# Two programs of a two-block kernel joined into one, and most matmuls of zeros left out

**Trace summary.** The page is one execution under the profiler, slowest core; times in us unless marked ns, Lnnn a source line. Parts: engine busy times, 40 slices in busy tenths (PEclk is TensorE's granted clock), DMA queues, the critical chain, the costliest instruction groups (busy, mean ns, idle before and its releaser), DMA issues.

```text
span 416.6 us, 8580 instructions; the slowest of 8 cores (413.2 to 416.6 us)
## 1 busy us (share of the span) xinstructions
PE 350.0 (84%) x3029; PEld 252.5 (61%) x3029; DVE 272.3 (65%) x680; ACT 258.5 (62%) x628; POOL 190.5 (46%) x222
## 2 busy tenths in 40 slices
PE   7287979989999999886578689989998878989996
PEld 2164646656766665654345456777886556668894
DVE  4222754546767657666779987974369999866365
ACT  1111624445686678783355778999555789998843
POOL 0331634353336525442178576364336678475330
PEclk9587986999999999999679999999999999999999
DMA  6301022102000720000022002032010031011001
GB/s 122 112 16 62 24 79 61 65 16 77 3 1 2 215 77 0 2 0 0 13 90 64 2 1 66 9 109 73 2 50 27 13 103 40 2 39 25 18 2 50
DMA packets 16565, 18.03 MB, mean 43 GB/s; under 512 B 3730, under 2 KB 13196, under 8 KB 16524
## 3 DMA queue, kind: packets, MB, share of 16 engines
q1 hardware_dynamic: 16524, 17.49, 14.9%
HBM read 7.46 MB, written 0.52 MB: 19 GB/s over the span
## 4 chain that ended last, share of the span: by engine, by line
PE 22%; POOL 9%; DVE 8%; issue 7%; ACT 4%; DMA 1%; POOLq 0%; ACTq 0%
POOL l_qk L2153 4%; PE bank L1899 4%; ACT l_probs L2252 3%; PE bank L1851 3%; PE bank L1836 2%; PE bank L1799 2%; PE bank L1814 2%; PE bank L1910 2%; POOL l_probs L2169 2%; DVE l_ra L2006 2%; DVE l_ss L2015 1%; PE bank L1725 1%; POOL l_qk L2162 1%; DVE l_rb L2010 1%; DVE l_mx L2040 1%
## 5 line engine op out<-in xcount | busy, mean ns | idle before, releaser
L2252 ACT ACTIVATE l_probs<-bank,l_negm,l_rn 128x128 f32<-128x128 f32 x128 | 56.8, 463 | 5.8 <-DVE l_negm L2044 5.6
L2153 POOL TENSOR_TENSOR l_qk<-l_ra,l_rb 128x512 f32<-128x512 f32 x32 | 40.9, 1284 | 19.3 <-DVE l_rb L2010 19.3
L127 PE MATMUL bank<-still 128*128 128x512 bf16 x131 | 45.3, 433 | 5.2 <-PEq L118 4.0
L2169 POOL TENSOR_TENSOR l_probs<-l_probs,l_rec 128x512 f32<-128x512 f32 x32 | 33.6, 1061 | 33.7 <-DVE l_rec L2052 33.7
L741 POOL TENSOR_SCALAR_AFFINE_SELECT a_probs<-a_probs 128x512 f32<-128x512 f32 x48 | 29.8, 637 | 38.4 <-ACT a_probs L817 38.3
L658 DVE TENSOR_REDUCE a_negm<-bank 128x2 fp32r<-128x512 f32 (+1 forms) x48 | 32.2, 687 | 21.5 <-PE bank L408 14.4
L1725 PE MATMUL bank<-l_wsplit,l_hsplit 128*128 128x512 f32 x96 | 30.7, 434 | 10.6 <-DVE l_rb L2010 8.4
L817 ACT ACTIVATE a_probs<-bank 128x512 f32<-128x512 f32 x48 | 27.0, 594 | 13.4 <-PE bank L452 13.2
L2040 DVE TENSOR_REDUCE l_mx<-bank 128x4 f32<-128x512 f32 x32 | 21.8, 680 | 10.0 <-PE bank L1799 9.9
L1725 PEld LDWEIGHTS bank<-l_wsplit,l_hsplit 128*128 128x128 f32 x96 | 16.6, 197 | 18.4 <-DVE l_rb L2010 12.2
L2252 ACT ACTIVATION_READ_ACCUMULATOR l_probs<-bank,l_negm,l_rn 128x1 f32 x128 | 26.8, 210 | 0.0
(11 more groups left out here) (270 smaller groups left out, 935.9 us busy)
## 6 DMA issues: line engine op xcount, KB each, us to landing
l_hv<-l_hsplit SPq DMA_DIRECT2D x8, 256.0 KB, 2.4
l_ve<-l_v SPq DMA_DIRECT2D x8, 256.0 KB, 3.2
a_k_dense<-a_qk_halves SPq DMA_DIRECT2D x12, 128.0 KB
a_q_apart<-a_qk_halves SPq DMA_DIRECT2D x48, 32.0 KB
l_wqkv<-in_wqkv SPq DMA_DIRECT2D x2, 768.0 KB, 4.9
l_hs<-l_h SPq DMA_DIRECT2D x8, 128.0 KB, 2.0
l_ve<-l_v SPq DMA_DIRECT2D x8, 128.0 KB, 3.1
l_w<-in_w SPq DMA_DIRECT2D x2, 341.0 KB, 5.5
```

Source lines behind the costliest of these rows:

```text
L127: g.nc.tensor.matmul(bank[:, :], g.still[:, 0:P], g.still[:, :], start=True, stop=True)
L2153: nc.gpsimd.tensor_tensor(qk[:, p, c, :, :], ra[:, c % 2, :, :], rb[:, c % 2, :, :], ALU.add).then_inc(s_sum, 1)
L2169: nc.gpsimd.tensor_tensor(probs[:, c, :, :], probs[:, c, :, :], rec[:, p, c, :].unsqueeze(2).to_broadcast([P, PAIRS, P]), ALU.mult).then_i ...
L2252: last = nc.scalar.activation(probs[:, c, k, :], sbank[c % 2][:, k * P:(k + 1) * P], ACT.Exp, bias=negm[:, p, c, k:k + 1], scale=rn[:, p, ...
```

**Timings so far.**

| | before |
|---|---|
| time, median of 3 runs | 418.53 us (416.83 to 423.74) |
| profiled execution, its own time | 419.69 us |
| its span on the slowest core | 416.6 us |
| TensorE matmuls (PE), busy | 350.0 us, 84%, 3029 instructions |
| VectorE (DVE), busy | 272.3 us, 65% |
| ScalarE (ACT), busy | 258.5 us, 62% |
| GpSimd (POOL), busy | 190.5 us, 46% |
| matmuls of zeros (line 127) | 131, 45.3 us of PE's busy time |
| mean granted TensorE clock, that core | 0.949 |

**Reference program.**

```python
# x: (32, 256, 128) f32; two blocks, each of two modulated parts
h = layernorm(x) * (1 + ca) + sa
x = x + ga * L0_attn(h)      # 16 heads of 8, rotary, causal window of 128
h = layernorm(x) * (1 + cb) + sb
x = x + gb * L0_ffn(h)       # top-1 of 8 experts
h = layernorm(x) * (1 + ca1) + sa1
x = x + ga1 * L1_attn(h)     # a gated linear recurrence along the sequence
h = layernorm(x) * (1 + cb1) + sb1
x = x + gb1 * L1_ffn(h)      # two layers of local attention (8 heads of 64, window 64) and gated MLP
return x
```

**Change tried.** Both programs become one: the three parts give their stages to one `in_turn` per engine, with places over the whole kernel, so that stages of the local part may stand between stages of the first part. There is no meeting of the engines and no clearing of semaphores; the local part counts on from what the first part left in the same semaphores (`since`). Its tiles lie over those of block 0's attention and experts (`OVER_MIDDLE` columns apart from the recurrence's tiles), so its first stages wait until the experts are done; the banks are dealt anew, with waits on the recurrence's last reader of each. All orders are new, that of the first loads too. Of the 131 matmuls of zeros nine are left.

```diff
-        m = block1_local_weights(g, ctx)
-        before_local(g, m)
-        recycle(g)
-        block1_local(g, m)
-
-
-def recycle(g):
-
-    with g.nc.Block() as block:
-        @block.gpsimd
-        def _(pool):
-            g.nc.clear_and_free_semaphores(g.taken)
-    g.taken.clear()
+        all_stages(g, ctx)
...
-            (load(0), 0, (0,)),
-            (load(1), 0, (1,)),
-            (load(2), 0, (2,)),
...
-            (load(8), 0, (9,)),
...
+            (load(0), 0, (1,)),
+            (load(1), 0, (2,)),
+            (load(2), 0, (5,)),
...
+            (load(8), 0, (0,)),
...
-            (stay_warm, 0, (0, 1, 2, 3, 4, 5, 6, 7, 8, 9, 10, 11, 12, 13, 14, 15, 16, 18, 19, 20, 21, 22, 24, 25, 26, 27, 29, 30, 31, 32, 34, 37, 40, 43, 44, 45, 48, 49, 50, 52, 53, 56, 57, 59, 72, 74, 75, 76, 79, 84, 85, 86, 89, 90, 92, 105, 112, 114, 117, 122, 124, 126, 127, 128, 134, 143, 152, 161, 171, 177, 223, 242, 267, 283, 286, 288, 290, 291, 293, 295, 296, 298, 301, 302, 305, 306, 313, 315, 320, 321, 322, 327, 328, 330, 333, 337, 338, 339, 341, 342, 343, 344, 345, 348, 349, 351, 354, 359, 360, 364, 365,)),
+            (stay_warm, 0, (20, 21, 31, 40, 119, 121, 207, 224, 257,)),
...
+def all_stages(g, ctx):
+
+    m = block1_local_weights(g, ctx)
+    r = block0_experts_weights(g, ctx)
+    a, f, l = Names(), Names(), Names()
+    with ExitStack() as early:
+        middle(g, early, r, m, a, f, l)
+        block0_attention(g, early, r, a)
+    block1_local(g, ctx, m, a, f, l)
+    block = ctx.enter_context(g.nc.Block())
...
+    @block.tensor
+    def _(pe):
+        in_turn(*a.tensor(pe), *f.tensor(pe), *l.tensor(pe))
...
+    def since(eng, sem, b, per=1, part=None):
+
+        if b >= 0:
+            eng.wait_ge(sem, begun[sem] + b * per + (per if part is None else part))
...
-        pbank, trbank, sbank, ptbank, obank, ybank = (g.bank[0], g.bank[2]), g.bank[4], g.bank[5:7], g.bank[1], g.bank[3], g.bank[7]
...
+    pbank, trbank, sbank, ptbank, obank, ybank = (g.bank[1], g.bank[2]), g.bank[4], g.bank[5:7], g.bank[7], g.bank[0], g.bank[3]
...
-                (stay_warm, 0, (0, 1, 2, 4, 5, 9, 12, 17, 26, 33, 38, 39, 41, 43, 44, 45, 46, 47, 48, 49,)),
...
+        def normalise(b, p):
+            if b == 0:
+                after(dve, f.experts_done, B - 1)
+            after(dve, f.std_ready, b)
+            since(dve, s_xT, b - 2)
```

More of the change, by code:

```diff
@@ L970, in middle @@
     yr = sb("yr", [P, 2, S])
+    w1 = sb("w1", [P, E0, HID0])
+    own = sb("own", [E0, HT0, P], BF16)
+    xhat = sb("xhat", [P, 2, T, D])
+    hT = sb("hT", [P, 2, S])
+    xc = sb("xc", [P, 2, S])
+    sq = sb("sq", [P, 2, S])
+    var = sb("var", [P, 2, T])
+    rstd = sb("rstd", [P, 2, T])
+    xn = sb("xn", [P, 2, S])
+    top = sb("top", [P, 2, T])
+    pick = sb("pick", [P, 2, T, E0])
+    first = sb("first", [P, 2, T])
+    hot = sb("hot", [P, 2, T, E0], BF16)
+    hotT = sb("hotT", [E0, B, S])
+    hotTb = sb("hotTb", [E0, B, S], BF16)
+    h1 = sb("h1", [P, 2, HT0, S])
+    hm = sb("hm", [P, 2, HT0, S])
+    y = sb("y", [P, 2, S])
     biasps, ready_d, lam, rate, prep = (sem(n) for n in "biasps ready lam rate prep".split())
@@ new lines, in vector @@
+            (add, 0, (92, 110, 127, 148,)),
+            (stats, 0, (93, 111, 128, 149,)),
+            (gates_normalise, 0, (100, 115, 130, 150,)),
+            (gates_clip, 0, (104, 121, 137, 155,)),
+            (gates_scale, 0, (106, 125, 141, 159,)),
+            (lin_bias, 0, (113, 131, 144, 163,)),
+            (gate_input, 0, (129, 138, 160, 173,)),
+            (bound, 0, (134, 145, 157, 174,)),
+            (recur, 0, (135, 146, 164, 178,)),
+            (out_residual, 0, (140, 153, 168, 181,)),
@@ new lines, in middle, with _ @@
+    f.experts_read, f.norm_read, f.lin_read, f.gates_read, f.norm2_read, f.down_read = s_add, r_xn, r_xrg, r_tanh, o_xm, o_yr
+    f.pe_signals = {"biasps": biasps}
+    f.dve_signals = {"xhat": s_xhat, "xn": s_xn}
+    f.act_signals = {"gelu": s_gelu, "hT": s_hT, "sq": s_sq, "var": s_var}
+    f.pool_signals = {"rstd": s_rstd}
+def all_stages(g, ctx):
[7 more added lines that the diff above has]
+    block = ctx.enter_context(g.nc.Block())
+    @block.sync
+    def _(sp):
+        in_turn(*a.sync(sp), *f.sync(sp), *l.sync(sp))
+        sp.wait_ge(g.stored, B * 16)
+    @block.tensor
+    def _(pe):
+        in_turn(*a.tensor(pe), *f.tensor(pe), *l.tensor(pe))
+    @block.vector
+    def _(dve):
+        in_turn(*a.vector(dve), *f.vector(dve), *l.vector(dve))
+    @block.gpsimd
+    def _(pool):
+        in_turn(*a.gpsimd(pool), *f.gpsimd(pool), *l.gpsimd(pool))
+    @block.scalar
+    def _(act):
+        in_turn(*a.scalar(act), *f.scalar(act), *l.scalar(act))
@@ new lines, in block1_local @@
+    w1split = sb("w1split", [P, SPLIT - 1, 2 * HID1], F32R)
+    xc = sb("xc", [P, 2, S])
+    sqx = sb("sqx", [P, 2, S])
+    var = sb("var", [P, 2, T])
+    rstd = sb("rstd", [P, 2, T])
+    xn = sb("xn", [P, 2, S])
+    xsplit = sb("xsplit", [P, 2, SPLIT - 1, S], F32R)
+    oT = sb("oT", [P, 2, PAIRS, S])
+    h = sb("h", [P, B, S + 1])
+    one = sb("one", [P, 1])
+    eps = sb("eps", [P, 1])
+    power = sb("power", [P, T])
+    xhat = sb("xhat", [P, 2, T, D])
+    mask = sb("mask", [P, T, P], BF16)
@@ new lines, in block1_local @@
+    wsplit = sb("wsplit", [P, SPLIT - 1, 3, INNER], F32R)
+    hs = sb("hs", [P, 2, S])
+    hsplit = sb("hsplit", [P, 2, SPLIT - 1, S], F32R)
+    hv = sb("hv", [P, 2, SPLIT - 1, S], F32R)
+    sq = sb("sq", [P, 2, INNER])
+    ss = sb("ss", [P, 2, CH, H1])
+    rn = sb("rn", [P, 2, CH, H1])
+    ra = sb("ra", [P, 2, H1, DH1])
+    rb = sb("rb", [P, 2, H1, DH1])
+    qk = sb("qk", [P, 2, CH, H1, DH1])
+    qkT = sb("qkT", [P, 2, QK, PAIRS, S])
+    v = sb("v", [P, 2, T, INNER])
+    ve = sb("ve", [P, 2, T, INNER])
@@ new lines, in block1_local, with again @@
+    mx = sb("mx", [P, 2, CH, PAIRS])
+    negm = sb("negm", [P, 2, CH, PAIRS])
+    rsum = sb("rsum", [P, 2, CH, PAIRS])
+    rec = sb("rec", [P, 2, CH, PAIRS])
+    probs = sb("probs", [P, CH, PAIRS, P])
+    pT = sb("pT", [P, 2, PAIRS, P])
+    begun = {}
+    def again(signals, **places):
+        for name, counted in places.items():
+            begun[signals[name]] = counted
+            yield signals[name]
+    s_xT, s_proj, s_v, s_tr, s_S, s_pt, s_pv, s_wo, s_bias, s_mean, s_sumx, s_bc, s_up, s_down = again(
+        a.pe_signals, xT=4, qk=8, v=4, nT=16, S=48, ST=48, pv=16, wo=4, setps=1, bt=16, oT=4, firstps=1, yT=4, modps=1)
@@ new lines, in block1_local @@
+    s_yT, = again(f.pe_signals, biasps=1)
+    (s_att, s_b1, s_clip, const_set, s_ff, s_hm, s_mx, s_negm, s_out, s_rec, s_rn, s_rope, s_rot, s_ss, s_trc, s_w1, s_w1lo,
+     s_wlo, s_xc) = again(a.dve_signals, add=4, bo=2, mod=5, columns=1, first=1, gated=1, max=48, mom=20, nrm=16, ones=1, power=1,
+                          rope=16, raw=8, ready=1, rs=16, silu=1, still=1, agg=8, xhat=4)
+    s_xhat, s_xn = again(f.dve_signals, xhat=4, xn=4)
+    s_exp, s_gelu, s_hT, s_oc, s_ptc, s_root, s_sq, s_sqx, s_var, s_vc = again(
+        a.act_signals, exp=48, hi=4, hT=4, oTc=4, pvc=16, tanh=1, nTc=16, wqk=1, vc=4, y=4)
@@ new lines, in block1_local, with moved @@
+    xcbank, statbank, upbank, dbank, yTbank = g.bank[1], g.bank[2], (g.bank[4:6], g.bank[6:8]), g.bank[0], g.bank[3]
+    hTbank = g.bank[0]
+    biasbank = (g.bank[1], ybank)
+    hidden = lambda k, which: slice(which * HID1 + k * P, which * HID1 + k * P + size[k])
+    turn = lambda p, k: (p * HT1 + k) % 2
+    heads = lambda t: t.rearrange("p (h d) -> p h d", h=H1)
+    own = lambda i, rows, first: h[rows, i % B, first:first + S]
+    def moved(eng, sems, i, p, dmas=1):
+        if i >= 0:
+            eng.wait_ge(sems[p], 16 + (i // 2 + 1) * 16 * dmas)
@@ new lines, in sync, with load_qkv, load_up, shift @@
+    def sync(sp):
+        def load_qkv(layer, p):
+            since(sp, s_wlo, layer - 1)
+            sp.dma_start(wqkv[:, :, :].rearrange("p m e -> p (m e)"), I["wqkv"][layer]).then_inc(wqkv_in, 16)
+        def load_up(layer, p):
+            since(sp, s_w1lo, layer - 1)
+            sp.dma_start(w1[:, :], I["w1_1"][layer]).then_inc(w1_in, 16)
+        def shift(i, p):
+            if i == 0:
+                since(sp, const_set, 0)
+            if i < B:
+                since(sp, s_hT, i)
+            else:
+                since(sp, s_ff, i - B)
+            since(sp, s_split, i - 2, 2)
+            sp.dma_start(hs[:, p, :], h[:, i % B, 0:S]).then_inc(s_hs[p], 16)
+        def shift_again(i, p):
+            since(sp, s_split, i, 2)
+            since(sp, s_v, i - 2, T)
+            sp.dma_start(hv[:, p, :, :].bitcast(F32), hsplit[:, p, :, :].bitcast(F32)).then_inc(s_hv[p], 16)
+        def shift_v(i, p):
+            since(sp, s_vc, i, T)
+            since(sp, s_pv, i - 2, CH)
+            for dst, src in ((ve[0:HALF, p, :, :], v[0:HALF, p, :, :]), (ve[HALF:P, p, 1, :], v[HALF:P, p, 0, :])):
+                sp.dma_start(dst, src).then_inc(s_ve[p], 16)
```

(208 more changed lines are left out.)

1528 lines of the change are left out of this document (621 added, 907 removed).

**Outcome.** New time over old: 1.0189, so slower.

The changed kernel takes 425.38 us (median of 4 runs, 424.54 to 428.47) against 418.66 us; the ratio is 1.0189, with a 95% interval of 1.0116 to 1.0262. It is slower by about 2%, and the interval leaves open whether by more than that. Some executions fall in a slower state of the chip, whatever the kernel; the ratios leave them out, the medians do not.

What follows compares the result with a forecast made beforehand. The prediction took one dependent chain around the seam between the two programs as the bound, with nothing saturated. It summed 418.5 - 10 (seam) - 2 (zeros) + 4 (clock) = 410, put the likeliest case at 409.5 us, range 399 to 422.

Steps and rivals of the forecast that it cites:

- The seam at its start: Between the two programs: batch 0's local chain starts when batch 0 is ready; at best 13 us earlier, counted as 10 us.
- their 7.5 us: Batch 0's pieces from normalised tile (203.03 us) to first projection (210.51) were forecast to keep this length.
- The addition at 187.09 us: Taken as batch 0's last block 0 addition; with statistics of about 2 us after it, the projection could start near 197.
- The rest shifts with it: Behind the first projection: VectorE and ScalarE take over, the rest moves earlier too, so the 10 us counted reaches the end.
- "2 us" saved: Matmuls of zeros on TensorE: leaving them out saves perhaps 2 us where one stands in front of ready work.
- "4 us" for the clock: First 100 us: without the zeros another slow-clock stretch was expected, losing roughly half its busy time, 4 us.
- The slow clock after the seam should go too: Behind the seam: the low granted clock was expected to vanish, a reason for putting the likeliest case at 409.5 us.
- The way to the other side that was named: Clock near a half through most of 20 to 80 us and at the seam: about 427 us; slower by over 2%: 0.17.
- its 16 us for attention: In that slower case, the products of attention take up to 16 us more, more than the seam gives.

**Why the prediction was wrong.**

The kernel came out at 425.4 us, not at 409.5, slower and not faster. The main cause: the stages behind the seam did not keep their length. On the slowest core the local part starts 9.7 us earlier and then takes 16.3 us longer, 203.4 us instead of 187.1. Of these, 12 us come from the new order of its stages: with the local part put wholly behind the first part it takes 200.0 us in the new order and 188.0 in the old. The overlap is worth some 18 us, and leaving out the zeros costs 12.7 us in the old program. The chain of runs, each one step from the one before, as ratios to the kernel before:

| step | ratio | the step adds |
|---|---|---|
| the kernel before with nine zeros | 1.0301 | +3.0% |
| joined, new order in the first part, old local orders, no overlap | 1.0275 | -0.3% |
| the same with the new local orders | 1.0621 | +3.5% |
| with the overlap: the changed kernel | 1.0189 | -4.3% |

This chain is one path, and its steps do not simply add. With 111 zeros put back into the joined program the ratio is 1.0159 (1.0099 to 1.0218), so along that path the joining with all its new orders costs 1.6%, and leaving out the zeros 0.3%, which is within the intervals. The first addition of attention shows it: 98.1 us in the kernel before, 104.9 without the zeros in the old order, 104.7 with 111 zeros in the new one. Either change alone makes it late.

- **The seam at its start: right in size.** The forecast was that batch 0 need not wait for batch 3, and the first projection comes about 10 us earlier. It moved from 210.51 to 200.86 us. The pieces in between did not keep their 7.5 us: from the normalised tile to the projection it is now 12.0 us (188.90 to 200.86). The addition at 187.09 us, from which the forecast counted as the last one of block 0, belongs to the recurrence, in block 1. Putting all local stages behind the first part made the kernel about 18 us slower, so the overlap was real, and larger.
- **"The rest shifts with it": the step that failed.** The prediction took the stages behind the seam to be the same work in the same order, and put a change of their length at nothing. They were not: every engine's order was dealt anew. From its first square to its last centred tile the local part took 187.1 us before and 203.4 after, so the 9.7 us won at its start became 6.6 lost at its end. With no overlap in either run, the new local order took 200.0 us and the old one 188.0, and the times were 445.0 and 433.5 us. The remaining 3.4 us appear only with the overlap. There stages of batch 0 stand between those of the recurrence, and the last addition of batch 3 moved from 197.75 to 231.89 us; that this is what costs them was not tested. Joining without overlap, old local orders kept, costs nothing beyond the intervals (the step of -0.3%).
- **The zeros, "2 us" saved and "4 us" for the clock: mis-sized for the old program, not for the joined one.** The sum gave 2 us net (its terms add up to 410.5, not 410). The kernel before with nine zeros instead of 131 was 12.7 us slower; in the joined program, putting 102 zeros back made no difference beyond the intervals. The prediction looked for one slow stretch in the first 100 us. In the old program 6.8 us were lost there (the first addition of attention at 104.9 us instead of 98.1), and another 7 us by the end of the recurrence. Of these, 5 lie behind the experts, where the granted clock had been 1.00 with the zeros and fell to 0.50 and 0.57 in whole windows. The zeros were 4.81 us of PE's 18.06 busy us from 160 to 180 us.
- **"The slow clock after the seam should go too": it moved.** From 200 to 210 us the granted clock is 0.72 to 1.00 on the eight cores, against 0.50 and 0.51 before. But it is 0.50 to 0.83 from 190 to 200 us (0.75 to 1.00 before) and 0.52 to 0.92 from 220 to 230 us (0.96 to 1.00 before); on the slowest core it is 0.50 and 0.52 there, with TensorE 7.5 and 8.1 us busy in 10. The Trainium skill says in "TensorE: Matmul & The Clock Gate", section "What's actually happening", that the engine's default is the throttled state and activity lifts it; the trace agrees on the direction, as the clock in the old program fell from 1.00 to 0.57 and 0.67 between 180 and 200 us where the zeros were taken out.
- **The way to the other side that was named** (the clock stays low through the first 80 us and at the seam, 427 us) has the right kind of cause for the step of 3.0%, but not for the result alone. That its 427 us is close to the 425.4 measured is luck: its 16 us for attention is worked out from no row, and the longer local part is not in it. In the joined program 111 zeros in all gave 427.5 us and 47 gave 424.8, the latter with the mean granted clock up from about 0.96 to 0.974.

What stays open is how the parts share the loss when they act together: the cost of the local order was measured without overlap, that of the zeros in the old program. With overlap, the second layer's old order alone brought the ratio from 1.0189 to 1.0061. The new order of the first part, whose first matmul on data starts at 17.57 us instead of 8.35, was never put back by itself. And it stays open whether the clock still sets the time in the joined program: over its four runs the cores with the lower mean clock are the longer ones (some 2.4 us per 0.01), but zeros that raised it gained nothing.

**What to carry to other kernels.**

When a change joins two programs, look at what it does to the order inside each of them, not only at the seam: measure one landmark where the second part starts and one near its end, and compare the stretch. Time won where a chain starts is kept only if the later batches still arrive in time and the engines' orders still fit. Matmuls that compute nothing can be worth 3% in one order of work and nothing that can be measured in another, so they are to be tried again after every change of order, by themselves.

**What the runs showed of the hardware.**

The granted clock of the profile can read 1.00 where TensorE runs slowly. In the changed kernel the column is 1.00 for all of the first 80 us, but the same matmul of 512 columns took 0.61 us at 44 us and 0.38 at 53 us (timeline of its slowest core):

```profile
44.18 0.61 PE L392 MATMUL bank<-a_mask,ident_b 128*128 128x512 bf16 x1 [0.29 <-DMA a_q_apart<-a_qk_halves]
...
53.45 0.38 PE L392 MATMUL bank<-a_mask,ident_b 128*128 128x512 bf16 x1
```

The kernel before has this matmul at both levels of the column, on its slowest core. It took 0.39 us at 41 us, where the column is 1.00, and 0.63 at 61 us, where it is 0.51 from 60 to 70 us:

```profile
41.08 0.39 PE L405 MATMUL bank<-a_mask,ident_b 128*128 128x512 bf16 x1 [1.04 <-DMA a_q_apart<-a_qk_halves]
...
60.78 0.63 PE L405 MATMUL bank<-a_mask,ident_b 128*128 128x512 bf16 x1
```

So the changed kernel at 44 us is at the lower level too, though its column says 1.00; here only the durations tell, and the mean clock of a core is too high by such a stretch. The Trainium skill warns in "TensorE: Matmul & The Clock Gate", section "Seeing it yourself", that the clock's trace events have been seen to be unreliable; the trace agrees in so far as column and duration contradict each other at 44 us.

And the cores with the lower mean clock are the longer ones, though which of the two brings the other is not shown: in the changed kernel's profiled execution the spans lie between 414.9 and 422.7 us, and the two longest are those with the lowest mean clock (both 0.942):

```profile
core 3: 422.7 us, clock 0.942
...
core 6: 422.6 us, clock 0.942
core 7: 414.9 us, clock 0.965
```
